# Low parts of converted key tiles moved from VectorE to GpSimd, with eight tiles converted and new places in the unit

## What was changed

GpSimd makes the low parts of the converted tiles, in a loop behind its two additions of the unit; VectorE only casts. Position 12 joins the converted ones, so there are eight. The table of sums of the later units (`SUMS`), the places of the carried pieces (`BEGIN`, `END`, `GATE_ACT`, `EARLY`) and those of the casts in VectorE's list (`CONVERT`) are new. One scratch tile (`m_t`) lies in the spent weight buffer instead of in memory of its own.

```diff
--- before.py
+++ after.py
@@ -66,7 +66,7 @@
 
 
 LEFT, RIGHT, ALL, PARTS = slice(0, BLK // 2), slice(BLK // 2, BLK), slice(0, BLK), None
-CONV = (3, 6, 15, 18, 21, 24, 27)
+CONV = (3, 6, 12, 15, 18, 21, 24, 27)
 NCONV = len(CONV)
 TURN = [4 * i for i in range(NCONV)]
 REST = [k for k in range(KT) if k not in TURN]
@@ -83,13 +83,14 @@
     40: [(29, RIGHT)], 41: [(30, RIGHT)], 42: [(28, LEFT), (30, LEFT)], 43: [(31, ALL)]
 }
 SUMS = {
-    1: [(0, ALL)], 3: [(1, ALL), (2, LEFT)], 7: [(2, RIGHT)], 8: [(3, PARTS)],
-    10: [(4, ALL), (5, LEFT)], 11: [(5, RIGHT)], 12: [(6, PARTS), (7, RIGHT), (8, RIGHT)], 14: [(7, LEFT), (8, LEFT), (10, LEFT)],
-    15: [(11, LEFT)], 16: [(9, ALL), (11, RIGHT)], 18: [(10, RIGHT), (12, RIGHT), (13, LEFT)], 20: [(12, LEFT), (13, RIGHT)],
-    23: [(14, ALL), (15, PARTS), (16, LEFT)], 26: [(16, RIGHT), (17, ALL), (18, PARTS)], 28: [(19, ALL)], 30: [(20, ALL), (22, RIGHT)],
-    32: [(21, PARTS)], 34: [(22, LEFT), (23, LEFT)], 35: [(23, RIGHT), (26, RIGHT)], 37: [(24, PARTS), (25, ALL), (26, LEFT)],
-    38: [(28, LEFT)], 39: [(28, RIGHT)], 40: [(27, PARTS), (29, LEFT)], 42: [(30, ALL)],
-    43: [(29, RIGHT), (31, ALL)]
+    1: [(0, ALL)], 3: [(1, ALL), (2, RIGHT)], 4: [(2, LEFT)], 8: [(3, PARTS)],
+    10: [(4, ALL), (5, RIGHT)], 11: [(5, LEFT)], 12: [(8, LEFT)], 13: [(6, PARTS), (7, LEFT)],
+    14: [(7, RIGHT), (8, RIGHT)], 15: [(9, LEFT), (11, RIGHT)], 16: [(9, RIGHT), (10, ALL)], 18: [(11, LEFT), (13, ALL)],
+    21: [(12, PARTS)], 22: [(16, LEFT)], 23: [(14, ALL), (17, RIGHT)], 24: [(16, RIGHT)],
+    25: [(15, PARTS), (17, LEFT)], 27: [(20, RIGHT)], 28: [(20, LEFT)], 29: [(18, PARTS), (19, ALL)],
+    31: [(23, RIGHT)], 32: [(21, PARTS)], 33: [(22, ALL)], 35: [(23, LEFT)],
+    36: [(24, PARTS), (25, ALL), (26, LEFT)], 38: [(26, RIGHT), (28, RIGHT)], 39: [(29, LEFT)], 40: [(29, RIGHT)],
+    41: [(27, PARTS), (28, LEFT)], 43: [(30, ALL), (31, ALL)]
 }
 
 
@@ -118,14 +119,14 @@
     assert TABLE[min(TABLE)][0] == (0, ALL) and TABLE[NGRP - 1][-1] == (KT - 1, ALL)
 assert [p for g in sorted(SUMS) for p, q in SUMS[g] if q is PARTS] == list(CONV)
 assert all(FIRST[last_group(p * HG)] == p * HG and GROUPS[last_group(p * HG)] == HG for p in CONV)
-CONVERT = {"turn_h": (3,), "add_h": (6,), "turn_x": (15,), "gate0": (18,), "gate1": (21,), "gate2": (24,), "gate3": (27,)}
+CONVERT = {"turn_h": (3,), "add_h": (6,), "grid_x": (12,), "turn_x": (15, 18,), "gate0": (21,), "gate1": (24,), "gate3": (27,)}
 FH = F // 2
 
 
-BEGIN = {9: "P", 17: "X", 21: "G0", 24: "G1", 29: "G2", 33: "G3"}
-END = {1: "H0", 2: "H1", 4: "D0", 6: "D1"}
-GATE_ACT = {23: 0, 28: 1}
-EARLY = (1, 2, 4, 9, 33)
+BEGIN = {9: "P", 17: "X", 20: "G0", 26: "G1", 30: "G2", 34: "G3"}
+END = {0: "H0", 2: "H1", 5: "D0", 7: "D1"}
+GATE_ACT = {22: 0, 29: 1}
+EARLY = (2, 5, 9, 17, 26, 30)
 PREP = {3 + 4 * i: i for i in range(9)}
 
 LAST_SIG, LAST_HI, LAST_V = 3, 4, 12
@@ -314,7 +315,7 @@
         m_x1 = sb("m_x1", [P, 2, D])
         m_xn = sb("m_xn", [P, D])
         m_e = sb("m_e", [P, D])
-        m_t = sb("m_t", [P, D])
+        m_t = carve(wgu[:, :, :].rearrange("p c n -> p (c n)"), 8 * D, [D])
         m_xq = sb("m_xq", [P, D])
         m_xs = sb("m_xs", [P, 2, D // 16])
         m_xqT = sb("m_xqT", [P, DC, P])
@@ -707,6 +708,12 @@
                     pool.tensor_tensor(m_x[:, :], m_x[:, :], bo[:, :], ALU.add).then_inc(l_xb, 1)
                     pool.wait_ge(l_f, 32 * (k + 1))
                     pool.tensor_tensor(m_f[:, :, :], m_f[:, :, :], m_f2, ALU.add).then_inc(l_fa, 1)
+                    u = HG * j + g
+                    for i, at in enumerate(CONV):
+                        c, q = parts_before(u) + i, last_group(at * HG)
+                        r = res[:, (NGRP // 2 * g + q // 2) % RES_CYCS, 0:HG, :]
+                        pool.wait_ge(b_hi, c + 1)
+                        pool.tensor_tensor(r_lo[c % 2], r, r_hi[:, c % 2], ALU.subtract).then_inc(b_lo, 1)
 
             units(unit)
 
@@ -1066,8 +1073,6 @@
                 dve.wait_ge(b_act, u * NGRP + q + 1)
                 wait(dve, b_hv, c - 1)
                 dve.tensor_copy(r_hi[:, c % 2], r).then_inc(b_hi, 1)
-                dve.wait_ge(b_hi, c + 1)
-                dve.tensor_tensor(r_lo[c % 2], r, r_hi[:, c % 2], ALU.subtract).then_inc(b_lo, 1)
 
             def convert_after(u, what):
                 for at in CONVERT.get(what, ()):
```

## The program it belongs to

```python
q, k = _l2_normalize(x_norm @ w_q), _l2_normalize(x_norm @ w_k)   # per head
v = x @ w_v
align = jnp.einsum('bhqd,bhkd->bhqk', q, k)
resonance = 0.5 + 0.5 * jnp.tanh((align - 0.27) * 15.0)
modulation = resonance * gate_q[..., :, None] * gate_k[..., None, :]
fused = jnp.einsum('bhqk,bhkd->bhqd', modulation, v)
attn = fused @ w_o + b_o
...
x = _layernorm(x + attn)
h = silu(fp4_linear(x, w_gate)) * fp4_linear(x, w_up)
x = _layernorm(x + fp4_linear(h, w_down))
```

## Baseline

| what | value |
|---|---|
| median of three runs | 4176.03 us |
| the profiled execution, its own time | 4177.97 us |
| its span | 4176.1 us |
| TensorE busy | 4000.1 us (96%) |
| ScalarE busy | 3967.2 us (95%) |
| VectorE busy | 2894.3 us (69%) |
| GpSimd busy | 280.9 us (7%) |
| ScalarE sigmoid, L822, 2816 times | busy 3726.9 us, idle before it 36.7 us |
| TensorE f32 sums, L1440, 1624 tiles | busy 1641.2 us |
| TensorE f16 sums, L1451, 420 tiles, three input names | busy 168.0 + 82.6 + 82.3 us |
| VectorE casts to f16, L1068, 420 times | 1229 ns each |
| VectorE low parts, L1070, 210 and 210 times | 2299 and 2293 ns each |
| chain of waits | ScalarE 75%, TensorE 17%, VectorE 5% |

### One profiled run, no edit

The page is one execution under the profiler, slowest core; times in us unless marked ns, Lnnn a source line. Parts: engine busy times, 40 slices in busy tenths (PEclk is TensorE's granted clock), DMA queues, the critical chain, the costliest instruction groups (busy, mean ns, idle before and its releaser), DMA issues.

```text
span 4176.1 us, 86960 instructions
## 1 busy us (share of the span) xinstructions
PE 4000.1 (96%) x36280; PEld 1421.6 (34%) x36280; DVE 2894.3 (69%) x4614; ACT 3967.2 (95%) x3287; POOL 280.9 (7%) x196
## 2 busy tenths in 40 slices
PE   8989999999999999999999999999999999999997
PEld 5652223333333333333333333333333333333334
DVE  6765057777777777777777777777777777777777
ACT  5669999999999999999999999999999999999993
POOL 2330000000000000000000000000000000000001
PEclk9999999999999999999999999999999999999998
DMA  4465343444344443443344434443344434443441
GB/s 125 133 149 88 69 81 76 88 75 85 80 78 81 85 80 79 84 82 82 77 86 78 84 80 83 77 84 82 80 82 83 82 77 86 79 83 77 87 77 36
DMA packets 285759, 350.79 MB, mean 84 GB/s; under 512 B 117312, under 2 KB 218560, under 8 KB 268736
## 3 DMA queue, kind: packets, MB, share of 16 engines
q1 hardware_dynamic: 285376, 345.37, 40.8%
HBM read 292.24 MB, written 52.95 MB: 83 GB/s over the span
## 4 chain that ended last, share of the span: by engine, by line
ACT 75%; PE 17%; DVE 5%; issue 3%; DMA 0%; SPq 0%; POOL 0%; POOLq 0%; ACTq 0%; DVEq 0%
ACT room L822 73%; PE ps L1440 8%; PE ps L1425 5%; PE ps L1451 1%; ACT vz L834 1%; DVE room L967 1%; PE ps L1381 0%; DVE xnT L957 0%; DVE st L921 0%; PE ps L1373 0%; DVE sm L892 0%; DVE sm L891 0%; DVE sm L893 0%; PE ps L1392 0%; PE ps L1376 0%
## 5 line engine op out<-in xcount | busy, mean ns | idle before, releaser
L822 ACT ACTIVATE room<-ps 128x1024 f32<-128x1024 f32 (+1 forms) x2816 | 3726.9, 1428 | 36.7 <-PE ps L1425 16.7
L1440 PE MATMUL ps<-room,vt 128*16 128x256 f32 (+1 forms) x20000 | 1641.2, 436 | 0.9 <-issue 0.9
L1425 PE MATMUL ps<-qs,room 64*128 64x512 f16 x8198 | 1359.3, 384 | 126.3 <-ACT room L822 108.4
L1068 DVE CAST r_hi<-room 128x2048 f16<-128x2048 f32 x420 | 516.0, 1229 | 432.6 <-ACT room L822 426.5
L1425 PEld LDWEIGHTS ps<-qs,room 64*128 64x128 f16 x8198 | 293.2, 93 | 1349.5 <-ACT room L822 969.1
L1440 PEld LDWEIGHTS ps<-room,vt 128*16 128x16 f32 x20000 | 447.6, 96 | 807.0 <-issue 622.6
L1070 DVE TENSOR_TENSOR xnT<-room,r_hi 128x2048 f16<-128x2048 f32 x210 | 482.7, 2299 | 7.2
L1070 DVE TENSOR_TENSOR xT<-room,r_hi 128x2048 f16<-128x2048 f32 x210 | 481.5, 2293 | 7.2
L1477 PE MATMUL ps<-wguT,m_xqT 128*128 128x352 f32 x960 | 348.2, 485 | 0.0
L707 POOL TENSOR_TENSOR m_x<-m_x,bo 128x256 f32<-128x256 f32 x60 | 109.5, 1826 | 3539.0 <-DMA m_x<-in_L_attn_x_dram 3539.0
L1477 PEld LDWEIGHTS ps<-wguT,m_xqT 128*128 128x128 f32 x960 | 162.6, 189 | 117.0 <-issue 66.2
(11 more groups left out here) (187 smaller groups left out, 2658.8 us busy)
## 6 DMA issues: line engine op xcount, KB each, us to landing
room<-k_parts SPq DMA_DIRECT2D x520, 256.0 KB, 4.5
vt<-v_gated SPq DMA_DIRECT2D x260, 256.0 KB, 2.7
qs<-q_parts SPq DMA_DIRECT2D x520, 32.0 KB, 3.9
gqb<-q_gates SPq DMA_DIRECT2D x256, 64.0 KB, 2.2
fused_t<-fs SPq DMA_DIRECT2D x512, 32.0 KB, 1.7
vht<-v_parts SPq DMA_DIRECT2D x65, 224.0 KB, 2.5
room<-in_L_attn_x_dram SPq DMA_DIRECT2D x16, 512.0 KB, 4.6
v_gated<-vz SPq DMA_DIRECT2D x64, 128.0 KB, 2.2
```

The source lines that it names most:

```text
L822: act.activation(res[:, c, o:o + m, :], ps[:, o:o + m, :], ACT.Sigmoid, scale=2 * SHARP / QK_UP ** 2, bias=-2 * SHARP * THRESH).then_inc(b ...
L1068: dve.tensor_copy(r_hi[:, c % 2], r).then_inc(b_hi, 1)
L1425: ins = pe.matmul(ps[:, BANK[n % 2] + i, :], ks[o:o + HROWS, par, h // 2, kt * P:(kt + 1) * P], qs[o:o + HROWS, par, h // 2, :], start=Tru ...
L1440: ins = pe.matmul(ps[32 * h:32 * h + w, SUM_BANK, cols], v, r, start=at == 0, stop=at == KT - 1, skip_group_check=True)
```

## Forecast, written ahead of the run

The prediction took ScalarE to bound the steady units, with TensorE just behind. It counted 13 us from the eighth converted tile and a few more from placement, less a few for late low parts: 4163 us, range 4137 to 4200.

## Measured

Run time went up by 3.0%.

| | before | after |
|---|---|---|
| median of four runs | 4176.62 us | 4301.03 us |
| ratio, 95% interval | 1 | 1.0298 (1.028 to 1.0316) |
| span of the profiled execution | 4176.1 us | 4302.2 us |
| TensorE busy | 4000.1 us | 4043.9 us |
| ScalarE busy | 3967.2 us | 3968.5 us |

The kernel is 3.0% slower, 124 us. ScalarE has the same work as before (1.3 us more) and 125.7 us more idle time before its sigmoids, so the loss is waiting. VectorE was busy for 505 us less, and nothing came of it.

A forecast was written before the change was run, and what follows sets the result against it.

The forecast's parts named there:

- VectorE's pieces would be ready sooner: VectorE loses seven subtractions and gains one cast, about 15 us a unit; pieces ready sooner, above all before the unit's end.
- late low parts would cost a few us: GpSimd's low parts, sometimes late for TensorE's sums, take a few us off the expected gain.
- ScalarE comes first, and a unit can win 0.55 us at most: Steady units: ScalarE needs about 58.5 of 59.06 us, so other engines can give back some 33 us over 60 units.
- the eighth f16 tile saves 13 us on TensorE: TensorE's sums: one more converted tile takes 0.79 us instead of 1.01 in f32, 0.22 us a unit.
- cast and subtraction fit into the four or five groups: Low parts: cast and GpSimd subtraction need about 5.4 us; sums stand 5.4 to 6.3 us behind, a narrow fit.
- The way to slower: First unit of four: GpSimd's loaded additions delay the low part, TensorE stalls 2 to 3 us, about 4210 us; slower 0.28.

## Looking back

### Why the prediction was wrong

The main cause of the 124 us by which the kernel became slower is that the low parts went to an engine whose queue and whose access to memory are tied to others. Of it, 67 us come from the order of GpSimd's queue in the first unit of four (15 of the 60 later units), where two additions that wait for loads stand ahead of the first low part, and 49 us from GpSimd's last subtraction of a unit holding VectorE up while it runs. Both are shown by taking them away: with the two additions put behind the first low part the kernel took 4233.71 us instead of 4301.03, and with VectorE making the last low part as well, 4184.76 us. The 7 us that are left over the 4177.6 us before come out of two runs that leave most of the low parts out. With the last low part of a unit made for one column of 512 the kernel took 4183.32 us, and with all eight made so 4171.75 us: the other seven subtractions cost 12 us, and without any the kernel lies 6 us under the one before. The prediction was 4163 us, in a range of 4137 to 4200. Two of its steps failed: that VectorE's pieces would be ready sooner, and that late low parts would cost a few us.

- **That ScalarE comes first, and a unit can win 0.55 us at most** (33 us in all). That ScalarE comes first held. ScalarE's work did not change (3967.2 and 3968.5 us busy), and the lost time shows as its idle time (125.7 us more before its sigmoids). No run came near the 33 us; the best lies 6 us under the kernel before.

- **That the eighth f16 tile saves 13 us on TensorE.** Missed, though the run with all eight low parts cut to one column reached 4171.75 us: its unit lasts 58.98 us against 59.06. The term was made from averages, 1.01 us for an f32 tile and 0.79 us for an f16 one. The first is a little off in itself: the row of 1641.2 us holds 1564 tiles and not 1624, since the first tile of each of the 64 units has a row of its own (64 units of 31 tiles, less 420), which makes 1.05 us. The larger miss is that the tables of sums changed as well. From 2200 to 3400 us the f32 sums took 507.3 and 22.4 us before and 501.0 and 22.4 us in the run with the last low part cut to one column, the f16 sums 112.3 us and 127.3 us: per unit (some 20.3 in each window) 0.3 us less and 0.75 us more. TensorE's timeline before has a reason for it:

```profile
2210.88 0.62 PE L1440 MATMUL ps<-room,vt 128*16 128x256 f32 x8
...
2217.82 1.04 PE L1440 MATMUL ps<-room,vt 128*16 128x256 f32 x16
...
2219.96 1.49 PE L1440 MATMUL ps<-room,vt 128*16 128x256 f32 x24
```

  One half tile takes 0.62 us, two in a row 1.04 and three 1.49, so a half costs some 0.43 us and each unbroken row of f32 sums some 0.19 us on top, however many it holds. The new table has two halves fewer (0.86 us), but splits the rest into 27 such rows where the old one had 24 (0.57 us, the first tile of a unit left out of both). That leaves 0.29 us saved, an estimate, and 0.3 us was measured. No experiment changed the number of such rows alone.

- **That VectorE, freed of 15 us a unit, has its pieces ready sooner, above all at the unit's end.** This is the step that failed in every unit, and it cost 49 us. It added up VectorE's own work and took no account of what GpSimd's subtraction, now running beside it, does to it. At the unit's end VectorE's scaling of 44 elements stood until the 4.09 us subtraction ended: 3.38 us, where it takes 0.19 us without it. The product behind it was held as well in most units, beside GpSimd's next addition (1.36 against 0.89 us). So the quantised input `xh` of the next transposes came late, as did what follows it, TensorE waited 1.03 us, and a unit took 59.90 us, where it takes 58.98 us with the last low part cut to one column. The trace before had the same thing the other way round, in a row that the prediction itself quoted: GpSimd's addition of 1.86 us that ended 0.6 us after VectorE's subtraction. The same addition takes 0.73 us in the changed kernel, where VectorE does not subtract. It was read as a risk that GpSimd would be late, and not as a sign that the two exclude each other. The Trainium skill, "SBUF — State Buffer", section "SBUF: two separate sides", states it as an exclusive lock on a shared port pair: whichever starts first, GpSimd's operation or VectorE's operation in a two-port mode or with two inputs in that memory, has it for the whole instruction. The trace agrees, with the held scaling and the subtraction ending within 0.05 us of each other.

- **That cast and subtraction fit into the four or five groups, with a few us for late low parts.** The fit held: TensorE waited for a low part in one unit of four alone (15 times, 53.9 us in all), and there for the order of the queue; everywhere else the 4.08 us fitted. The few us are the other step that failed: late low parts cost 67 us.

- **The way to slower, priced at 34 us and given as the lesser chance.** It said that GpSimd's two loaded additions stand ahead of the first low part. The mechanism was the right one, and its size was about half: a stall of 2 to 3 us in each of 15 units was reckoned, and 4.5 us in each were lost. TensorE stood 3.6 us on average, 4.97 us in the unit read closely. There the additions ended at 2025.97, about 10 us after `fs` (the finished sums whose store and load the second addition waits for), and the low part itself took 5.04 us instead of 4.08, because a cast of VectorE (2025.76, 1.29 us) had started first. ScalarE then stood 6.04 us (4.41 and 1.63), since TensorE did the waiting output projection ahead of more scores. Since the wait was plain in the rows before (a load landing at 2207.45, a cast ending near 2207.1), it belonged in the sum, and not in a lesser chance beside it. Even the 4210 us that this way gave lay 91 us too low: the stall was sized at half, and the hold at the unit's end was not in it.

### What to carry to other kernels

Work moved to an idle engine takes that engine's queue with it: look for each operation that waits for a load and stands ahead of the new work. For GpSimd beside VectorE, don't add up busy times; lay the two timelines over each other and ask, for each long operation on one, which short operation on the other falls into it and who needs that one's result. An operation of 0.2 us in front of a late result is enough to pass on most of a 4 us hold (3.2 us of it here).

### What the runs showed of the hardware

- The hold goes both ways and does not ask for the size of the held operation: a scaling of 44 elements took 3.20 us more beside GpSimd's subtraction, and GpSimd's addition took 1.83 us beside VectorE's subtraction and 0.73 us without it. In the changed kernel, VectorE operations that were not held while GpSimd subtracted were a reduction (0.88 us, 128x704) and the products that read PSUM (0.52 us). Held were single-input scalings and casts (mean 1495 ns, 1229 before) and a product with two inputs in SBUF (1.36 us for 0.89). The scaling's 0.49 us in the kernel before was itself a short hold, behind an addition of GpSimd: it takes 186 ns when nothing is beside it.
- A held operation counts as busy. VectorE gave up 420 subtractions (964 us) and took on 60 casts (74 us), 890 us less work, and its busy time fell by only 505 us. The other 385 us are an estimate of the time that it was held in all.
- After TensorE's wait of 4.97 us the granted clock from 2031 to 2036 us was 0.66 on average. From 2032 to 2034 us it was 0.50, the lower of the two levels (1.2 GHz), and the four matmuls of the output projection took 2.08 us instead of 1.13. From 2036 us on it was 1.00 again (2.4 GHz). Here a stall on that engine cost more than its own length. The windows of the changed kernel (us, PE busy, PEld busy, DVE busy, ACT busy, POOL busy with counts, PEclk, DMA share, GB/s):

```profile
2026.00:2031.00 5.00, 0.05 (x2) 0.00 (x0) 1.05 (x1) 2.07 (x2) 5.00 (x2) 1.00 1.12 138
2031.00:2036.00 5.00, 4.98 (x30) 1.89 (x34) 1.33 (x5) 1.89 (x2) 3.99 (x1) 0.66 0.60 66
2032.00:2033.00 1.00, 1.00 (x4) 0.54 (x3) 0.00 (x0) 0.52 (x1) 1.00 (x1) 0.50 1.25 132
2036.00:2046.00 10.00, 9.88 (x122) 2.84 (x116) 7.49 (x28) 9.96 (x8) 2.13 (x1) 1.00 0.30 62
```
